# A decoder's attentions with the next scores and transposes issued ahead of the output product, and its experts' eight sums each in a bank of its own

## The edit

In the attentions, TensorE issues the scores of turn t+1 (first half) and the transposes of turn t+2 ahead of the output product of turn t-1. VectorE takes the maximum of those scores first, then adds branch and residual, then subtracts the maximum, and then takes the moments. The helper that added and took moments is cut in two; for other stages the order stays. In the experts' end, each of the eight groups gets its own PSUM bank and its own scale and shift, the waits for reused ones go, and the eight identity matmuls of X are issued before the first wait for the returned rows.

```diff
-    def moments_vector(self, dve, t, branch, residual):
+    def add_vector(self, dve, t, branch, residual):
+        dve.wait_ge(self.done.sem, self.done.before(t, 1))
+        self.nc.vector.tensor_tensor(self.total[:, :, :], branch, residual, ALU.add).then_inc(self.added.sem, 1)
+
+    def moments_vector(self, dve, t):
         nc = self.nc
-        dve.wait_ge(self.done.sem, self.done.before(t, 1))
-        nc.vector.tensor_tensor(self.total[:, :, :], branch, residual, ALU.add).then_inc(self.added.sem, 1)
         dve.wait_ge(self.added.sem, self.added.now(t, 1))
...
         # attention, TensorE
         def turn(t, par):
             if here(t):
                 turn_probs(t, 0)
+            if here(t + 1):
+                scores(t + 1, 1 - par, 0)
+            if here(t + 2):
+                transposes(t + 2)
             if here(t - 1):
                 project(t - 1)
-            if here(t + 2):
-                transposes(t + 2)
-            if here(t + 1):
-                scores(t + 1, 1 - par, 0)
             if here(t + 2):
                 queries_keys(t + 2)
...
         # attention, VectorE
+        def add_branch(t):
             dve.wait_ge(residual_done.sem, residual_done.now(t, 1))
             dve.wait_ge(projected.sem, projected.now(t, 1))
-            tail.moments_vector(dve, t, p_y, residual[:, :, :])
+            tail.add_vector(dve, t, p_y, residual[:, :, :])
...
             if here(t - 1):
                 divide(t - 1, 1)
-                take_moments(t - 1)
             if here(t + 1):
-                shift(t + 1, 0)
+                take_max(t + 1, 0)
+            if here(t - 1):
+                add_branch(t - 1)
+            if here(t + 1):
+                subtract_max(t + 1, 0)
+            if here(t - 1):
+                tail.moments_vector(dve, t - 1)
             if here(t):
                 divide(t, 0)
...
         # experts
-        shift = sb("shift", [P, 2, GT])
-        minus_mean = sb("minus_mean", [P, GT])
-        rstd = sb("rstd", [P, 2, GT])
+        shift = sb("shift", [P, GROUPS, GT])
+        minus_mean = sb("minus_mean", [P, GROUPS, GT])
+        rstd = sb("rstd", [P, GROUPS, GT])
-        p_sum = (b[1], b[2])
+        p_sum = (b[4], b[0], b[1], b[2], b[5], b[6], b[7], b[3])
...
-                if g:
-                    pool.wait_ge(shift_ready, g)
...
-                if g >= 2:
-                    pool.wait_ge(written, g - 1)
...
+            def begin_sum(g):
+                pe.matmul(p_sum[g][:, :], W["ident"], group(g), start=True, stop=False)
+
             def sum_up(g):
                 pe.wait_ge(back_landed[g], 16)
-                if g >= 2:
-                    pe.wait_ge(written, g - 1)
-                pe.matmul(p_sum[g % 2][:, :], W["ident"], group(g), start=True, stop=False)
...
+            pe.wait_ge(x_ready, SLOT_TILES)
+            pe.wait_ge(h_ready, SLOT_TILES)
+            for g in range(GROUPS):
+                if g == GROUPS - 2:
+                    pe.wait_ge(y_ready, SLOT_TILES)
+                begin_sum(g)
             for g in range(GROUPS):
                 sum_up(g)
```

More of the change, by code:

```diff
@@ L505, in take_moments @@
             dve.wait_ge(ff2_done.sem, ff2_done.now(g, 1))
-            tail.moments_vector(dve, g, by_tile(p_f2[:, :]), x_twice[:, :, :])
+            tail.add_vector(dve, g, by_tile(p_f2[:, :]), x_twice[:, :, :])
+            tail.moments_vector(dve, g)
         def write(g):
@@ L976, in divide, with take_moments @@
             normalise(t, p)
-        def take_moments(t):
+        def add_branch(t):
             dve.wait_ge(residual_done.sem, residual_done.now(t, 1))
             dve.wait_ge(projected.sem, projected.now(t, 1))
-            tail.moments_vector(dve, t, p_y, residual[:, :, :])
+            tail.add_vector(dve, t, p_y, residual[:, :, :])
+        def take_moments(t):
+            add_branch(t)
+            tail.moments_vector(dve, t)
         def turn(t, par):
@@ L1483, in take_moments @@
             dve.wait_ge(y_done.sem, y_done.now(t, 1))
-            tail.moments_vector(dve, t, p_x[:, 1:2, :], residual[:, :, :])
+            tail.add_vector(dve, t, p_x[:, 1:2, :], residual[:, :, :])
+            tail.moments_vector(dve, t)
         def write(t):
@@ L2508, in _ @@
                 pool.wait_ge(tail.aggregated.sem, tail.aggregated.now(g, 1))
-                if g:
-                    pool.wait_ge(shift_ready, g)
-                nc.gpsimd.tensor_tensor(minus_mean[:, :], W["zeros"][:, 0:GT], tail.moments[:, :, 0], ALU.subtract)\
+                nc.gpsimd.tensor_tensor(minus_mean[:, g, :], W["zeros"][:, 0:GT], tail.moments[:, :, 0], ALU.subtract)\
                     .then_inc(negated, 1)
@@ L2514, in _ @@
                     .then_inc(tail.floored.sem, 1)
-                if g >= 2:
-                    pool.wait_ge(written, g - 1)
                 pool.wait_ge(tail.floored.sem, tail.floored.now(g, 1))
-                nc.gpsimd.tensor_tensor(rstd[:, g % 2, :], tail.var_eps[:, :], W["minus_half"][:, 0:GT], ALU.pow)\
+                nc.gpsimd.tensor_tensor(rstd[:, g, :], tail.var_eps[:, :], W["minus_half"][:, 0:GT], ALU.pow)\
                     .then_inc(tail.rooted.sem, 1)
@@ L2521, in _ @@
                 pool.wait_ge(negated, g + 1)
-                nc.gpsimd.tensor_tensor(shift[:, g % 2, :], minus_mean[:, :], rstd[:, g % 2, :], ALU.mult)\
+                nc.gpsimd.tensor_tensor(shift[:, g, :], minus_mean[:, g, :], rstd[:, g, :], ALU.mult)\
                     .then_inc(shift_ready, 1)
@@ L2597, in down @@
                 last.then_inc(y_done, 1)
+            def begin_sum(g):
+                pe.matmul(p_sum[g][:, :], W["ident"], group(g), start=True, stop=False)
             def sum_up(g):
                 pe.wait_ge(back_landed[g], 16)
-                if g >= 2:
-                    pe.wait_ge(written, g - 1)
-                pe.matmul(p_sum[g % 2][:, :], W["ident"], group(g), start=True, stop=False)
-                pe.matmul(p_sum[g % 2][:, :], W["ident"], back[:, g * GT:(g + 1) * GT, 0, :], start=False, stop=False)
-                pe.matmul(p_sum[g % 2][:, :], W["ident"], back[:, g * GT:(g + 1) * GT, 1, :], start=False, stop=True)\
+                pe.matmul(p_sum[g][:, :], W["ident"], back[:, g * GT:(g + 1) * GT, 0, :], start=False, stop=False)
+                pe.matmul(p_sum[g][:, :], W["ident"], back[:, g * GT:(g + 1) * GT, 1, :], start=False, stop=True)\
                     .then_inc(summed, 1)
@@ L2713, in _ @@
                 for j in range(GT):
-                    last = nc.scalar.activation(X[:, g * GT + j, :], p_sum[g % 2][:, j * D:(j + 1) * D], ACT.Identity,
-                                                bias=shift[:, g % 2, j:j + 1], scale=rstd[:, g % 2, j:j + 1])
+                    last = nc.scalar.activation(X[:, g * GT + j, :], p_sum[g][:, j * D:(j + 1) * D], ACT.Identity,
+                                                bias=shift[:, g, j:j + 1], scale=rstd[:, g, j:j + 1])
                 last.then_inc(written, 1)
@@ L2846, in _ @@
                 for j in range(GT):
-                    last = nc.vector.bn_stats(tail.stats[:, j, :], p_sum[g % 2][:, j * D:(j + 1) * D])
+                    last = nc.vector.bn_stats(tail.stats[:, j, :], p_sum[g][:, j * D:(j + 1) * D])
                 last.then_inc(tail.counted.sem, 1)
```

## What the kernel has to compute

```python
x = _layernorm(x + conv_gru_ffn(x))
x = _layernorm(x + xattn(q=x, k=ctx, v=ctx))        # 16 heads of 8, attention 0
x = _layernorm(x + soft_mixture(x))
x = _layernorm(x + attn(x))                         # 16 heads of 8, causal window of 32, attention 1
x = _layernorm(x + latent_cross(ctx, x))
x = _layernorm(x + experts(x))

# attention:
scores = scale * einsum('bhqd,bhkd->bhqk', qp, kp)
probs  = softmax(scores, axis=-1)
out    = merge_heads(einsum('bhqk,bhkd->bhqd', probs, vp)) @ Wo

# experts:
gates = softmax(xf @ router_w); top_v, top_i = top_k(gates, 2)
out   = sum over the token's two experts of gate * (silu(rms(x) @ W1) @ W2) + two shared experts
```

## Where the time went without the edit

| What | Value |
|---|---|
| Time, median of 3 runs (lowest to highest) | 1390.54 us (1390.48 to 1392.22) |
| Profiled execution: time; span | 1396.88 us; 1395.1 us |
| Busy shares: TensorE, VectorE, ScalarE, GpSimd | 83%, 62%, 60%, 41% |
| Steady turn of attention 0 (output product to output product, 256.71 to 267.00) | 10.29 us |
| Steady turn of attention 1 (869.71 to 880.66) | 10.95 us |
| GpSimd's four operations on one group of the experts' end (1356.65 to 1358.42) | 1.77 us |
| One pass of 128x512 of those sums on TensorE at full clock / at half clock (start to start) | 0.43 / 0.85 us |
| Last expert matmuls end, first row sum starts | about 1332, 1350.58 |
| DMA in the stretch 1355 to 1360, then 1365 to 1370 | 240 GB/s, 0 GB/s |

### One profiled run, no edit

One profiled execution on the slowest core, in us unless ns is written; L12 is line 12 of the kernel. 1 busy time (PEld: TensorE's weight loads), 2 busy tenths in 40 slices (PEclk: granted clock), 3 DMA queues, 4 the chain that ended last, 5 costly groups with the idle time before them and its releaser, 6 DMA issues. The chain is left out here.

```text
span 1395.1 us, 30717 instructions
## 1 busy us (share of the span) xinstructions
PE 1159.6 (83%) x10016; PEld 826.1 (59%) x10047; DVE 869.4 (62%) x2238; ACT 834.8 (60%) x1849; POOL 578.7 (41%) x799
## 2 busy tenths in 40 slices
PE   3788799987999999999998989877778579649835
PEld 1465567665555555555555666656667466449822
DVE  3688578877566666666664777766888462127612
ACT  3666466665777777777765566536786464127513
POOL 2233354343222222222222444435655336757742
PEclk9899999999999999999999999988998759869978
DMA  9900000000000000000000000000000001124342
GB/s 309 103 19 1 8 17 11 11 11 2 1 0 0 0 0 0 0 0 0 0 0 5 2 0 0 0 9 13 12 15 11 1 0 45 54 78 106 104 155 61
DMA packets 55545, 40.65 MB, mean 29 GB/s; under 512 B 14432, under 2 KB 50016, under 8 KB 55344
## 3 DMA queue, kind: packets, MB, share of 16 engines
q1 hardware_dynamic: 50096, 27.42, 9.7%
q0 software_dynamic: 4512, 9.32, 2.1%
q10 hardware_dynamic: 864, 3.02, 0.6%
HBM read 23.21 MB, written 16.53 MB: 28 GB/s over the span
## 5 line engine op out<-in xcount | busy, mean ns | idle before, releaser
L1239 ACT ACTIVATE sm_hidden<-sm_p_h 128x1024 f32<-128x1024 f32 x128 | 124.2, 1023 | 105.4 <-PE sm_p_h L1332 103.7
L1342 PE MATMUL sm_p_g<-sm_hidden,sm_combine_t 128*64 128x512 f32 x512 | 124.1, 605 | 0.7 <-ACT sm_hidden L1239 0.7
L950 DVE TENSOR_REDUCE at_neg_max<-at_p_s 128x16 f32<-128x1024 f32 x64 | 78.4, 1224 | 41.8 <-PE at_p_s L794 41.6
L2503 POOL DMA_INDIRECT results<-ex_y_out,ex_x_in x77 | 75.6, 982 | 32.4 <-issue 18.2
L723 POOL TENSOR_TENSOR at_centred<-at_tail_total,at_tail_moments 128x256 f32<-128x256 f32 x32 | 19.6, 613 | 164.7 <-DVE at_tail_moments L110 164.7
L956 DVE TENSOR_TENSOR at_shifted<-at_p_s,at_neg_max 128x1024 f32<-128x1024 f32 x64 | 78.4, 1225 | 6.7
L910 ACT ACTIVATE at_probs_t<-at_p_pt 128x512 f32<-128x512 f32 x128 | 69.4, 594 | 22.0 <-PE at_p_pt L805 21.2
L1145 POOL TENSOR_TENSOR sm_rnorm<-sm_floor_ssq,minus_half 128x1 f32<-128x1 f32 x32 | 17.6, 549 | 156.4 <-DVE sm_floor_ssq L1419 156.4
L706 POOL TENSOR_TENSOR at_spread_k<-at_k_t,pack 128x1024 f32<-128x1024 f32 x32 | 60.6, 1893 | 47.3 <-ACT at_k_t L885 47.3
L794 PE MATMUL at_p_s<-at_spread_k,at_spread_q 64*128 64x256 f32 x512 | 76.1, 418 | 0.0
L2495 POOL DMA_INDIRECT sorted_rows<-ex_rows,ex_place x64 | 62.5, 976 | 25.5 <-issue 19.2
(11 more groups left out here) (338 smaller groups left out, 3403.3 us busy)
## 6 DMA issues: line engine op xcount, KB each, us to landing
ex_x_in<-sorted_rows SPq DMA_DIRECT2D x77, 65.0 KB, 1.8
sorted_rows<-zeros SPq DMA_DIRECT2D x1, 4966.5 KB, 40.9
ew<-w SPq DMA_DIRECT2D x1, 2048.0 KB, 13.9
at_c_in<-ctx SPq DMA_DIRECT2D x16, 128.0 KB
cr_c_in<-ctx SPq DMA_DIRECT2D x16, 128.0 KB, 2.1
ex_rows<-results SPq DMA_DIRECT2D x4, 512.0 KB, 8.2
ex_rows<-results ACTq DMA_DIRECT2D x4, 512.0 KB, 8.6
out<-X SPq DMA_DIRECT2D x8, 256.0 KB, 2.3
```

The source lines that it names most:

```text
L950: nc.vector.tensor_reduce(neg_max[:, p, :], p_s[p][:, :, :, :, :].rearrange("p h b j k -> p (h b j) k"), AX_X, ALU.max, negate=True).then_ ...
L1239: nc.scalar.activation(hidden[:, c, :, :].rearrange("p b h -> p (b h)"), p_h[c % 2][:, :, :].rearrange("p b h -> p (b h)"), ACT.Gelu).then ...
L1342: last = pe.matmul(p_g[rows(b), :], combine_t[:, par, c, rows(b)], hidden[:, c, b, :], start=(c == 0), stop=(c == C - 1))
L2503: nc.gpsimd.indirect_dma_start(out=results, out_offset=bass.IndirectOffsetOnAxis(ap=x_in[:, s, D + 1:D + 2].bitcast(I32), axis=0), in_=y_o ...
```

## Measured

The edit saved 2.5% of the run time.

The kernel takes 1356.75 us (median of 4 runs, 1351.56 to 1361.27) for 1391.38 us before (1390.48 to 1396.75): a ratio of 0.9747, 95% interval 0.9721 to 0.9773, 34.6 us less. The profiled execution took 1361.27 us.

A forecast was written before the change was run, and what follows sets the result against it. Bounds: the slowest engine, GpSimd, per group in the experts' end; ScalarE's features in the attention turns. 1390.5 - 16.5 (end) - 3 - 9 (attentions) = 1362 us, between 1354 and 1372.

The forecast's parts named there:

- both mechanisms: Experts' end: a bank per group and early identity matmuls, 16.5 us less; attentions: TensorE's wait before the output product filled, 3 and 9 us.
- the pace of the experts' end: Experts' end: a group about every 1.9 us, seven after the first shift taking 13.3 us.
- the gain of the attentions: Attentions: 3 us less in the first and 9 us less in the second, over some 14 turns each.
- the limit: Experts' end: with a bank per group the slowest engine sets the pace, GpSimd at 1.77 us, with gaps about 1.9.
- The gaps that I had added to GpSimd's 1.77 us: Experts' end: gaps between GpSimd's four operations per group, bringing 1.77 us to about 1.9 us.
- their limit: Attention turns: queries and keys need ScalarE's features, so only about 0.2 us goes in the first, 0.6 to 0.7 in the second.
- some 14 turns: Attentions: the per-turn gain counted over some 14 turns each, giving 3 and 9 us.
- The way to the other side: Attentions: both turns grow by 0.6 us, 32 turns cost 19 us, time 1393 us; slower by over 0.2% had chance 0.02.
- The feared loop: Attentions: VectorE's moments about 2 us later delay GpSimd's keys, then scores; about 10.2 us in the second, turn 10.3.

## Afterwards

### Why the prediction came out where it did

The prediction was 1362 us, between 1354 and 1372; the measured 1356.75 us lies inside that range, 5 us below the forecast. The direction and both mechanisms held; the pace of the experts' end and the gain of the attentions were mis-sized, both too small.

**The main cause.** Two independent halves make the 34.6 us. With the experts' end changed alone the kernel took 1373.75 us, 18.4 us less than before; with the attentions changed alone 1376.62 us, 15.5 us less. The end is shorter because no sum waits for ScalarE to free a bank (9.7 us of its stage) and the identity matmuls run before the rows return (7.9 us); the attentions, because TensorE fills the time in which it stood still ahead of the output product (a steady turn takes 10.03 us for 10.30 in the first, 10.24 for 10.94 in the second).

**The end: the limit held, its pace was mis-sized.** The prediction gave 16.5 us: first shift 0.8 us earlier, then a group every 1.9 us, by GpSimd's chain. The first shift came 0.9 us earlier behind the last write of results (13.9 for 14.8 us), and the stage shrank by 17.6 us. The step that failed is the pace: seven groups at 1.9 us are 13.3 us, and from the first shift to the last it took 12.3 us, a group every 1.72 us once under way. The gaps that I had added to GpSimd's 1.77 us do not show: from its second group on GpSimd goes from group to group without a wait. It is not the only limit. TensorE's four passes of 0.43 us come to the same 1.72, and VectorE waits for them 0.41 us per group. With six passes per group, by putting the identity matmuls back in place, the pace went to 2.57 us and the time to 1365.23 us, while GpSimd waited 0.86 us per group. So TensorE sets the pace with six passes; with four, it and GpSimd's chain are level, and no run tells which of them holds the other.

**The steady turns: right, with their limit.** The prediction said that of the 0.81 us wait only 0.2 us can go in the first attention, because queries and keys still need ScalarE's features, and 0.6 to 0.7 in the second. Measured: 10.30 to 10.03 us and 10.94 to 10.24 us. The wait moved to the features, 7.0 us in twelve turns of the first attention and at most 0.2 us a turn in the second.

**The attentions as a whole: too small.** The step that failed is the multiplication by some 14 turns, 3 and 9 us, as if only steady turns gained. By stage they gave 8.4 and 11.5 us in the trace after (7.2 and 11.5 with the attentions changed alone). Eleven steady intervals between adds are 3.1 and 7.7 us of that; the last four intervals of each attention shrank by 3.9 and 4.9 us, and in the first attention the first add came 2.1 us earlier (0.7 and 1.1 us are lost again outside these intervals).

These first and last turns are in part the order and in part the clock. At the start, with scores behind the transposes, TensorE waited 2.74 us for rows of the stage before, and the scores then took 2.08 us at half clock instead of 1.13; with scores first, the first add came 2.1 us earlier in three traces. But with the same new order and only the experts' identity matmuls put back in place, the scores ran at half clock too, and the first add came 0.2 us later than before. Why the clock fell there is open. With the new order in the loop turns only, the kernel took 1359.88 us, about 3 us more than the full change; the two intervals overlap, but the first scores went back to their wait and the last turns of the first attention grew by 1.5 us at the same clock. Even so the two attentions gained 5.4 and 11.0 us there, while twelve loop turns at 0.27 and 0.70 us come to 3.2 and 8.4. The rest shows behind the loop: the interval that leads out of it went from 11.5 to 10.5 us in the first attention and from 12.9 to 10.6 in the second, and the next one, in the first, took 12.0 us at a granted clock of 0.87 before and 10.5 us at 1.00 there, with the same order of steps. How the loop brings this about is left open.

**The way to the other side did not open.** The feared loop was late moments on VectorE, late keys on GpSimd, and scores that wait for them. In the second attention the keys end at 863.01 and the next scores' first matmul loads at 863.89, so 0.9 us was left. VectorE's new order was not needed either: with VectorE's order of before the kernel took 1355.41 us at the same turns, though VectorE then waited 16.5 us in twelve turns for the output product. It had the slack.

### What to carry to other kernels

When an engine stands still ahead of one step, put ready work there, then look for the next wait on the chain: in the first attention 0.81 us of wait bought 0.27 us, in the second 0.70, and the features' row told which. Count the first and last turns of a pipeline as terms of their own, and compare their granted clocks before giving a gain there to the order of steps. Waits on reused banks add up (30.8 us for what took 20.1 us with a bank for each group), and work that needs no late data belongs ahead of the wait (14.0 us).

### What the runs showed of the hardware that was not expected

The latent cross attention's stage is the same code in all these kernels, yet took from 139.8 to 145.2 us. Windows over it, of the kernel after (length, busy times, granted clock, DMA share, GB/s):

```profile
945.50:1090.70 145.20, 111.52 (x752) 100.30 (x750) 111.51 (x466) 103.25 (x341) 78.75 (x85) 0.87 0.04 10
```

of the kernel with the attentions changed alone:

```profile
946.30:1086.10 139.80, 106.05 (x751) 94.18 (x750) 111.22 (x466) 102.90 (x341) 78.53 (x85) 0.90 0.04 11
```

VectorE, ScalarE and GpSimd are busy as long as before; TensorE is busy 5.5 us longer at a granted clock of 0.87 instead of 0.90. Over the traces of all seven kernels the stage took 139.8 to 141.3 us at 0.90 or 0.91, and 142.7 to 145.2 us at 0.86 to 0.88; the kernel before had 142.7 us at 0.88. So the 2.5 us that the trace after seems to lose in this stage go with the clock of that execution, and are no sign of a cost of the change; executions of the kernel after differ by 9.7 us in all.

The start of attention 0 shows it without a change of code. From about the first scores on, ten us of the kernel with the identity matmuls in place, then of the kernel after:

```profile
160.50:170.50 10.00, 8.74 (x40) 5.90 (x40) 3.83 (x4) 4.50 (x8) 3.99 (x6) 0.50 0.04 13
161.20:171.20 10.00, 6.80 (x54) 4.94 (x56) 6.75 (x7) 6.39 (x13) 5.84 (x9) 1.00 0.04 13
```

The waits ahead were the same (1.39 and 1.07 us); one execution stayed at half clock for all ten us, the other at full clock.

The half clock also shows at the end: after 12.26 us of idle TensorE its first passes start 0.85 us apart, at a granted clock of 0.50 from 1332.5 to 1336 us, and later ones 0.43 us apart at 1.00. The Trainium skill, "TensorE: Matmul & The Clock Gate", section on the clock gate, has an idle array at 1.2 GHz and a busy one at 2.4. The rows agree with two levels, and at the end with the idle array; the ten us at 0.50 with TensorE busy for 8.74 of them do not fit a busy array at 2.4 GHz, if busy is what the profile counts.
